# A matrix-memory attention and soft mixture of experts on one core: the second row split moves to GpSimd, head means and unit 1 are reordered, and so are the stages behind the attention

## The edit

Five things are done. `split_rows(1)` is issued on GpSimd, after `residual(3)` of batch 1, and no longer on VectorE. The head means of batches 1 and 5 to 7 stand at other places of VectorE's order (batch 1 inside the loop, 5 to 7 all in batch 2), and GpSimd's `centre(1)` and `centre(7)` with them. On TensorE the scores of unit 1 stand ahead of the first state and factor. From batch 2 on GpSimd's residual additions wait for VectorE's sum of an earlier batch. Behind the attention the order on each engine is another: the logits of batch 0 one step earlier, one slot stage ahead of the last transposes, and the post-processing of the last batches at other steps.

```diff
--- before.py
+++ after.py
@@ -486,13 +486,28 @@
                 pool.tensor_tensor(SS[:, b, 6], SS[:, b, 4], neghalf[:, 0:NC], ALU.pow).then_inc(l_rs, 1)
 
 
+            def split_rows(g):
+
+                pool.wait_ge(row_step, 8 * g + 8)
+                ns = 2 * NS * g
+                pool.tensor_copy(MHL[:, g, 0], NM[0:GH, g]).then_inc(split, 1)
+                pool.tensor_copy(GHL[:, g, 0], G[0:GH, g]).then_inc(split, 1)
+                pool.wait_ge(split, ns + 2)
+                pool.tensor_tensor(RES[:, 0], NM[0:GH, g], MHL[:, g, 0], ALU.subtract).then_inc(res_step, 1)
+                pool.tensor_tensor(RES[:, 1], G[0:GH, g], GHL[:, g, 0], ALU.subtract).then_inc(res_step, 1)
+                pool.wait_ge(res_step, 2 * g + 2)
+                pool.tensor_copy(MHL[:, g, 1], RES[:, 0]).then_inc(split, 1)
+                pool.tensor_copy(GHL[:, g, 1], RES[:, 1]).then_inc(split, 1)
+                pool.wait_ge(split, ns + 4)
+                pool.tensor_tensor(MHL[:, g, 2], RES[:, 0], MHL[:, g, 1], ALU.subtract).then_inc(split, 1)
+                pool.tensor_tensor(GHL[:, g, 2], RES[:, 1], GHL[:, g, 1], ALU.subtract).then_inc(split, 1)
+
             ev(0)
-            centre(1)
             ev(1)
-
             pool.wait_ge(q_sb, NT)
             pool.wait_ge(vec_in, 16 * NVEC)
             recon_weight()
+            centre(1)
             centre(2)
             for b in range(NB):
                 pool.wait_ge(s_ps, NC * b + NC)
@@ -503,22 +518,24 @@
                         centre(3)
                     residual(2 * b + 1)
                     if b == 1:
+                        split_rows(1)
                         centre(4)
                 if b == 2:
                     centre(5)
                     residual(4)
+                    residual(5)
                     head_rs(0)
                     ev(4)
-                    residual(5)
+                    pool.wait_ge(x1_sb, 1)
                     centre(6)
+                    centre(7)
                 if b >= 3:
                     head_rs(b - 2)
                     if b + 2 < NB:
                         ev(b + 2)
                     lnrs(b - 3)
-                    if b == 4:
-                        centre(7)
                     if b < 5:
+                        pool.wait_ge(x1_sb, b - 1)
                         residual(b + 3)
                 if 4 <= b < NB - 1:
                     norm(b - 4)
@@ -531,17 +548,17 @@
 
             head_rs(NB - 2)
             norm(NB - 5)
-            head_rs(NB - 1)
-            dnorm(0)
             lnrs(NB - 3)
             norm(NB - 4)
+            dnorm(0)
             dnorm(1)
+            head_rs(NB - 1)
             lnrs(NB - 2)
+            dnorm(2)
             norm(NB - 3)
-            dnorm(2)
-            lnrs(NB - 1)
             norm(NB - 2)
             dnorm(3)
+            lnrs(NB - 1)
             dnorm(4)
             norm(NB - 1)
             for b in range(5, NB - 1):
@@ -719,14 +736,17 @@
                     edt(k - 3)
                 if 2 <= k <= NB + 1:
                     ecb(k - 2)
+                if k == 1:
+                    lsb(0)
+                if k == NB - 1:
+                    slot(k - 5)
                 if k < NB:
                     xnt(k)
-                if k == 0:
-                    heads(NB - 1, 0)
-                    heads(NB - 1, 1)
-                if 5 <= k:
+                if k <= 1:
+                    heads(NB - 1, k)
+                if 5 <= k and k != NB - 1:
                     slot(k - 5)
-                if 1 <= k <= NB:
+                if 2 <= k <= NB:
                     lsb(k - 1)
                 if k == 1:
                     sqn(NB - 4)
@@ -1069,12 +1089,13 @@
             gates(6)
             gates(7)
             args(1, 0)
+            args(1, 1)
+            scores(1)
             state(0)
             factor(0)
-            args(1, 1)
             for v in range(NT):
                 b, c = divmod(v, NC)
-                if v + 1 < NT:
+                if 1 <= v < NT - 1:
                     scores(v + 1)
                 if v == 4:
                     rows_transposes(1)
@@ -1099,14 +1120,17 @@
                     p_edT(k - 4) if k < NB + 3 else p_edT_last()
                 if 3 <= k <= NB + 2:
                     p_ecT(k - 3)
+                if k == NB - 1:
+                    p_slot(k - 5)
                 if k < NB:
                     p_xnT(k)
+                if k <= 1:
+                    recon(NB - 1, k)
                 if k == 0:
-                    recon(NB - 1, 0)
-                    recon(NB - 1, 1)
-                if 5 <= k:
+                    p_l(0)
+                if 5 <= k and k != NB - 1:
                     p_slot(k - 5) if k < NB + 4 else p_slot_last()
-                if 1 <= k <= NB:
+                if 2 <= k <= NB:
                     p_l(k - 1)
                 if 2 <= k <= NB + 1:
                     p_lT(k - 2)
@@ -1309,7 +1333,6 @@
             split_rows(0)
             token_cols(0)
             head_means(0)
-            head_means(1)
 
             def qf(b):
                 dve.wait_ge(f_ps, b + 1)
@@ -1444,24 +1467,26 @@
             for b in range(NB):
                 cmul(NC * b)
                 if b == 0:
+                    head_means(1)
                     gate_rows_a(1)
-                    qf(0)
-                    head_means(2)
                 if b == 1:
                     gate_rows_b(1)
                 if b == 2:
-                    split_rows(1)
+                    head_means(5)
                 if b >= 3:
                     post_b(b - 3)
                 if b >= 4:
                     lnorm(b - 4)
                 cmul(NC * b + 1)
                 if b == 0:
+                    qf(0)
+                    head_means(2)
                     head_means(3)
                 if b == 1:
                     gate_rows_c(1)
                 if b == 2:
                     token_cols(1)
+                    head_means(6)
                 if b >= 2:
                     post_a(b - 2)
                 if b >= 3:
@@ -1472,15 +1497,12 @@
                     unit_mu()
                 if b == 1:
                     head_means(4)
-                    head_means(5)
-                if 2 <= b < 4:
-                    head_means(b + 4)
+                if b == 2:
+                    head_means(7)
             post_a(NB - 2)
             post_b(NB - 3)
             lnorm(NB - 4)
-            post_a(NB - 1)
             lstats(NB - 3)
-            post_b(NB - 2)
             for k in range(1, NB + 5):
                 if 4 <= k <= NB + 2:
                     edc(k - 4)
@@ -1490,21 +1512,26 @@
                     dnorm_last()
                 if 3 <= k <= NB + 2:
                     ecT(k - 3)
+                if k == 3:
+                    post_a(NB - 1)
+                if k == 4:
+                    lnorm(NB - 3)
+                if k == 5:
+                    lnorm(NB - 2)
+                if k == 6:
+                    lstats(NB - 1)
                 if 2 <= k <= NB + 1:
                     colmax(k - 2)
+                if k == 6:
+                    lnorm(NB - 1)
                 if k <= NB:
                     rowmax(k - 1)
-                if k == 2:
+                if k == 1:
+                    post_b(NB - 2)
+                if k == 4:
                     lstats(NB - 2)
-                if k == 3:
+                if k == 5:
                     post_b(NB - 1)
-                    lnorm(NB - 3)
-                if k == 4:
-                    lnorm(NB - 2)
-                if k == 5:
-                    lstats(NB - 1)
-                if k == 6:
-                    lnorm(NB - 1)
             edc_last()
             slot_last()
             dve.wait_ge(ec_sb, NT)
```

## What the kernel has to compute

```python
# block 1: q = layernorm(x), k = v = ctx
itilde = gate_in @ Wi + bi;  ftilde = gate_in @ Wf + bf        # gate_in = [q, k, v]
csum   = cumsum(log_sigmoid(ftilde))
Dt     = tril(csum_i - csum_j) + itilde_j;  max_d = max_j Dt
C      = (qh @ kh.T) * exp(Dt - max_d) / TAU
H      = C @ vh / (max(|sum_j C|, exp(-max_d)) + 1e-6)
x1     = x + headnorm(H) * gn_w + gn_b
# block 2: xn = layernorm(layernorm(x1)) * gamma + beta
logits   = l2norm(xn) * scale @ l2norm(mu)          # 256 tokens x 256 slots per batch
dispatch = softmax(logits, tokens);  combine = softmax(logits, slots)
slot_in  = dispatch.T @ xn
out      = x1 + combine @ (gelu(slot_in @ w1 + b1) @ w2 + b2)
```

## Baseline

| what | before |
|---|---|
| median of 3 runs | 182.72 us (182.2 to 183.21) |
| the profiled execution's own time | 182.44 us |
| its span | 180.7 us |
| TensorE busy | 160.3 us (89%) |
| VectorE busy | 140.4 us (78%) |
| ScalarE busy | 96.7 us (53%) |
| GpSimd busy | 88.8 us (49%) |
| shares of the chain that ended last | TensorE 41%, VectorE 37%, issue 7%, ScalarE 4%, GpSimd 3% |
| granted TensorE clock, mean | 0.991 |

### Its profile

The page is one execution under the profiler, slowest core; times in us unless marked ns, Lnnn a source line. Parts: engine busy times, 40 slices in busy tenths (PEclk is TensorE's granted clock), DMA queues, the critical chain, the costliest instruction groups (busy, mean ns, idle before and its releaser), DMA issues.

```text
span 180.7 us, 4468 instructions
## 1 busy us (share of the span) xinstructions
PE 160.3 (89%) x1651; PEld 118.1 (65%) x1651; DVE 140.4 (78%) x352; ACT 96.7 (53%) x247; POOL 88.8 (49%) x126
## 2 busy tenths in 40 slices
PE   6978999898977996999999967899799998699992
PEld 2455576565755673767678945789688887376681
DVE  6669999799999899999999987967825842455642
ACT  8736852546642653566676469788848862400000
POOL 5554358498454975599595981761424500000000
PEclk9999999999999997899999999999999999999999
DMA  4899590000110000000000900000000000003324
GB/s 128 248 293 351 128 201 19 1 10 4 30 35 11 3 6 7 0 5 4 4 0 12 224 4 0 4 0 0 0 0 4 2 0 4 0 0 119 117 83 150
DMA packets 14101, 9.97 MB, mean 55 GB/s; under 512 B 5480, under 2 KB 14064, under 8 KB 14080
## 3 DMA queue, kind: packets, MB, share of 16 engines
q1 hardware_dynamic: 14080, 9.69, 19.7%
HBM read 7.39 MB, written 2.10 MB: 53 GB/s over the span
## 4 chain that ended last, share of the span: by engine, by line
PE 41%; DVE 37%; issue 7%; ACT 4%; POOL 3%; SPq 3%; DMA 2%; ACTq 0%; DVEq 0%; POOLq 0%
PE PS L1149 8%; PE PS L1030 7%; DVE D L1328 5%; PE PS L1137 4%; PE PS L982 4%; DVE W L1328 4%; DVE NRM L1358 3%; DVE QKT L1394 3%; DMA X<-in_x 2%; PE PS L1120 2%; DVE VM L1181 2%; DVE ST L1371 2%; POOL SM L475 2%; DVE QKT L1387 2%; DVE VM L1186 2%
## 5 line engine op out<-in xcount | busy, mean ns | idle before, releaser
L475 POOL TENSOR_TENSOR SM<-SM,neghalf 128x16 f32<-128x16 f32 x8 | 23.5, 2935 | 11.9 <-DVE SM L1350 11.9
L982 PE MATMUL PS<-MU,QKT 128*128 128x256 f32 x64 | 15.3, 381 | 0.7 <-ACT QKT L665 0.6
L613 ACT ACTIVATE W<-PS 128x512 f32<-128x512 f32 x16 | 9.6, 598 | 11.5 <-PE PS L856 11.1
L613 ACT ACTIVATE D<-PS 128x512 f32<-128x512 f32 x16 | 9.5, 596 | 10.9 <-PE PS L856 7.4
L891 PE MATMUL PS<-QKT 32*128 32x128 f32 x256 | 11.8, 298 | 3.9 <-DVE D L1328 2.5
L1149 PE MATMUL PS<-QKT,VE 128*128 128x256 f32 x64 | 14.6, 384 | 0.0
L891 PEld LDWEIGHTS PS<-QKT 32*128 32x128 f32 x256 | 8.6, 185 | 8.5 <-DVE D L1328 4.9
L377 POOL TENSOR_TENSOR VE<-C,VM 128x248 f32<-128x248 f32 x16 | 10.2, 657 | 7.8 <-DVE VM L1191 5.4
L1149 PEld LDWEIGHTS PS<-QKT,VE 128*128 128x128 f32 x64 | 11.9, 190 | 2.7 <-DVE QKT L1525 1.2
L982 PEld LDWEIGHTS PS<-MU,QKT 128*128 128x128 f32 x64 | 11.8, 190 | 2.6 <-issue 1.1
L1535 DVE SCALAR_TENSOR_TENSOR QKT<-PS,RCI,Q 128x256 f32<-128x256 f32 x16 | 7.0, 479 | 7.9 <-PE PS L1149 7.9
(11 more groups left out here) (188 smaller groups left out, 436.1 us busy)
## 6 DMA issues: line engine op xcount, KB each, us to landing
X<-in_x SPq DMA_DIRECT2D x8, 256.0 KB, 4.1
C<-in_ctx SPq DMA_DIRECT2D x16, 128.0 KB, 3.8
W<-in_L_ffn_w SPq DMA_DIRECT2D x4, 512.0 KB, 7.4
out<-QKT SPq DMA_DIRECT2D x7, 256.0 KB, 2.1
MROW<-MHL SPq DMA_DIRECT2D x18, 4.0 KB
MU<-in_L_ffn_mu SPq DMA_DIRECT2D x1, 256.0 KB, 5.9
GROW<-GHL SPq DMA_DIRECT2D x16, 6.0 KB
B2R<-in_L_ffn_b SPq DMA_DIRECT2D x16, 16.0 KB, 1.7
```

The source lines that it names most:

```text
L475: pool.tensor_tensor(SM[:, u, 4], SM[:, u, 3], neghalf[:], ALU.pow).then_inc(gn_rs, 1)
L613: act.activation(DEC[b % 2][:, c, half:H:2, :], PS[:, arg_bank(v, half), :].rearrange("p (h i) -> p h i", h=HPC), ACT.Exp).then_inc(dec_sb, 1)
L982: mm = pe.matmul(PS[:, 1, c * ES:(c + 1) * ES], XNT[:, b % 2, k, c * P:(c + 1) * P], MU[:, k], start=(k == 0), stop=(k == DC - 1))
```

## On the chip

Run time went down by 3.5%.

| what | before | after |
|---|---|---|
| median | 182.46 us (181.94 to 183.21, 4 runs) | 176.20 us (175.75 to 176.55, 4 runs) |
| ratio, 95% interval | | 0.9648 [0.9621, 0.9675] |
| span of the profiled execution | 180.7 us | 174.2 us |
| TensorE busy | 160.3 us | 159.7 us |
| VectorE busy | 140.4 us | 139.5 us |

The change makes the kernel 6.3 us faster, where 4.2 us were predicted. The work on TensorE is the same (160.3 and 159.7 us busy), so its idle time fell.

What follows compares the result with a forecast made beforehand. VectorE, busy 61.5 of 64 us, was taken to bound the attention loop, with TensorE close; behind it nothing was full. 182.7 - 2.9 (loop) - 1.3 (behind) = 178.5 us, range 175.5 to 181.3 us.

Steps and rivals of the forecast that it cites:

- 2.9 us from the loop: Attention loop: 4.06 us for the split, plus 0.5 for less stretching, minus 0.5 for GpSimd's stretching, minus 1.2 for TensorE.
- 1.3 us from behind it: Behind the loop: earlier batch 0 logits, slot 2 filling a 1.0 us wait, half of a 2.1 us wait, less some.
- The split off VectorE's path: Attention loop: moving the second split to GpSimd takes 4.06 us of VectorE from between two decay products.
- The stretch term: Attention loop: the split's operations on GpSimd will stretch some VectorE work, costing 0.5 us.
- the prediction's bound of 6.9 us: GpSimd, batch 1: the split's eight operations of 256 elements come to at most about 6.9 us, where it has room.
- The waits for the sum: Loop: GpSimd's residual additions wait until VectorE's sum is done, so less stretching, worth 0.5 us.
- TensorE's share in the loop: Attention loop: TensorE, with 5 us of room, takes back 1.2 us of the gain.
- nothing is full: From 97 to 118 us, behind the loop: TensorE has 16.9 of 21 us and waits for short chains through the other engines.
- half of TensorE's 2.1 us for GpSimd's normalization: Behind the loop: half of the 2.1 us that TensorE waits for GpSimd's normalization is taken back.
- The last tokens: Behind the loop: slot 2 stands before the last transposes and fills their wait of 1.0 us.
- The way to the other side: Behind the loop: the late last head factor delays the third normalization and last batches, split contention takes the rest: 184 us; slower 0.06.

## Looking back

### Why the prediction was right in total, and wrong in where

The kernel went from 182.5 to 176.2 us (ratio 0.9648 [0.9621, 0.9675]), and the main cause is the new order of the stages behind the attention loop: put alone into the old kernel it gave 177.6 us (0.9724 [0.9683, 0.9765]). The loop part alone (the split on GpSimd, the moved head means, the earlier scores of unit 1 and the waits for the sum) gave 181.4 us (0.9941 [0.9912, 0.9969]). The prediction named 178.5 us with 2.9 us from the loop and 1.3 us from behind it; measured were 1.1 and 5.0 us. That the total came within 2.3 us is partly luck, as the two errors had opposite signs: the predicted 2.9 us with the measured 5.0 would have given 174.8 us, below the range of 175.5 to 181.3 us.

**The split off VectorE's path.** The prediction took the 4.06 us of the second split, which stood between two decay products, as the gain, less 0.5 us for the work that GpSimd would stretch. The 4.06 us did go from there, but from unit 2 to unit 15 (a unit is one tile of one batch, with one decay product each) VectorE was busy for 53.44 us, against 53.57 us before: other operations took longer. Three gate rows of batches 4 to 7 stand between the products of units 2 and 3, which were 3.07 us apart before and are 5.09 us apart after, since they now run while GpSimd adds and scales. VectorE's rows, before

```profile
41.27 0.48 DVE L1223 SCALAR_TENSOR_TENSOR RES<-GT,JNK 32x256 f32<-32x256 f32 x1
41.79 0.68 DVE L1227 TENSOR_TENSOR_SCAN RES<-ones,RES 32x256 f32<-32x256 f32 x1
42.50 0.66 DVE L1230 TENSOR_TENSOR G<-GT,RES 32x256 f32<-32x256 f32 x1
...
44.93 1.18 DVE L1238 TENSOR_SCALAR NM<-M 32x256 f32<-32x256 f32 x1
```

and after

```profile
40.51 1.55 DVE L1247 SCALAR_TENSOR_TENSOR RES<-GT,JNK 32x256 f32<-32x256 f32 x1
42.10 0.99 DVE L1251 TENSOR_TENSOR_SCAN RES<-ones,RES 32x256 f32<-32x256 f32 x1
43.12 1.31 DVE L1254 TENSOR_TENSOR G<-GT,RES 32x256 f32<-32x256 f32 x1
...
46.20 0.28 DVE L1262 TENSOR_SCALAR NM<-M 32x256 f32<-32x256 f32 x1
...
53.03 0.73 DVE L1205 TENSOR_REDUCE VM<-C 128x8 f32<-128x256 f32 x2
53.80 2.15 DVE L1210 SCALAR_TENSOR_TENSOR VM<-C,VM 128x8 f32<-128x8 f32 x2
```

with GpSimd's rows beside them, after:

```profile
40.52 1.26 POOL L436 TENSOR_TENSOR X<-X,GNB 128x512 f32<-128x512 f32 x1
41.74 0.80 POOL L469 TENSOR_TENSOR EK<-C,TT 128x256 f32<-128x256 f32 x1
42.51 3.06 POOL L436 TENSOR_TENSOR X<-X,GNB 128x512 f32<-128x512 f32 x2
...
53.37 2.48 POOL L436 TENSOR_TENSOR X<-X,GNB 128x512 f32<-128x512 f32 x2
```

These three gate rows cost 2.02 us more, and the second step of the head mean of batch 6 went from 0.24 to 2.15 us, 1.91 us more: together 3.9 us. The other differences nearly cancel. The normalizations of four batches grew from 4.2 to 5.5 us, while the sums and the products ahead of them fell by 1.6 us and the negation above from 1.18 to 0.28 us, as GpSimd no longer adds beside it. The stretch term was mis-sized, 0.5 us for about 4. And it wasn't the split on GpSimd that stretched the gate rows, as they are as long (1.55 us for the first) with the split back on VectorE; most likely it was the moved head means and the centring behind them, which shifted GpSimd's additions onto them, but no run moved those alone. GpSimd itself took 4.3 us for the eight operations (46.88 to 51.15 us), under the prediction's bound of 6.9 us. So the price of the split depends on its company: from its first cast to VectorE's next work 4.15 us with GpSimd at work beside a part of it before, 2.56 us where GpSimd stood still. Put back on VectorE in the changed kernel, it cost 0.7 us by the medians (176.9 against 176.2 us), with intervals that overlap. The 1.1 us that the loop part did give are 0.2 us in the loop, and ahead of it 0.8 to 0.9 us between the head mean of batch 0 and unit 2.

The Trainium skill has this mechanism, in "SBUF — State Buffer", section "Who interferes with whom": a VectorE instruction with two inputs in SBUF contends with a GpSimd instruction that reads SBUF, one with at most one such input, outside the two-port modes, doesn't, and a reduction never does. This trace agrees: beside GpSimd's additions the reduction took 0.73 us as ever, the mean's second step with two SBUF inputs 2.15 instead of 0.24 us, and the decay product, which has one input in PSUM, 1.21 to 1.23 us in every batch.

**The waits for the sum.** The prediction gave them 0.5 us. The sum of batch 0 did fall from 1.65 to 0.69 us, but with the waits taken out it was short too (0.97 us), and the loop took the same time (55.12 against 55.11 us), so in the traces the term is zero.

**TensorE's share in the loop.** It was to take back 1.2 us as the next limit. It was never reached, because VectorE stayed full (61.5 of 63.6 us, TensorE 57.8); the term had nothing to act on.

**Behind the loop.** The step that failed is "nothing is full". In the stretch from 97 to 118 us before, VectorE was busy for 18.49 of 21 us and held 12.6 us of the chain that leads to the first slot stage (GpSimd 3.9, ScalarE 1.9 us), while TensorE was idle for 4.1 us. Its program had `post_a` of the last batch and `post_b` of the batch before it ahead of its first row maximum, and `lstats`, `post_b` and `lnorm` of the last batches ahead of the first stages that release the slot matmuls. The new order puts them later, nearer to their first readers. The row maximum of batch 0 on VectorE, before

```profile
106.46 0.68 DVE L1399 TENSOR_REDUCE SS<-QKT 128x2 f32<-128x512 f32 x1
```

and after

```profile
103.40 0.68 DVE L1422 TENSOR_REDUCE SS<-QKT 128x2 f32<-128x512 f32 x1
```

comes 2.1 us earlier counted from the last decay product (11.11 to 9.02 us), and the first slot stage 4.5 us earlier (23.80 to 19.34 us). The 2.1 us are the two pieces that no longer stand ahead of it: before, `post_a` took VectorE 0.72 us there and `post_b` 1.35 us. The prediction stopped at the last releaser: it took half of TensorE's 2.1 us for GpSimd's normalization, though GpSimd itself waited for VectorE's reciprocal, from 94 to 150 us before 12.0 us in five waits:

```profile
POOL QKT L529 <- DVE DR L1408: 12.0, 5, 4.3
```

With the old order of VectorE and GpSimd behind the loop restored, the kernel took 182.6 us, as if nothing had been changed; with the old order of TensorE and ScalarE 178.0 us. So VectorE's and GpSimd's order carries 4.2 of 5.5 us in the traces, and on top of it the early logits give 0.4 and the early slot 2 0.9 us. VectorE's order was not changed without GpSimd's, so how the 4.2 us divide is not shown; that VectorE's is the larger part is argued from the chain above, and from GpSimd's 4.28 us of idle time ahead of its first normalization before.

**The last tokens.** The term for the slot stage ahead of the last transposes, 1.0 us, was right in size: the pipeline from the first slot stage to the experts takes 30.03 us instead of 31.10, and the wait is gone. With TensorE's and ScalarE's old order put back it took 30.96 us, and a wait of 0.7 us for the last tokens returned.

**The way to the other side.** The prediction's worst case was that the last head factor, behind two normalizations on GpSimd, would delay the third one. It did no harm. It runs from 112.26 to 115.32 us and the next normalization on GpSimd starts at 116.39 us, for which TensorE waited 0.2 us.

### What to carry to other kernels

Where a tight loop hands over to a pipeline, look for the engine that is in front there, by its own window, and follow each wait of the big engine back past its last releaser; work whose first reader comes late, standing early in that engine's order, is what to move. The idle time of the big engine in that window gives the size of what reordering can win with no work removed: here TensorE was idle for 4.10 us from the last decay product to the first slot stage and for 0.43 us after, and the stretch became 4.46 us shorter. It is no strict bound, as TensorE's busy time there fell too, from 18.50 to 17.67 us. Work taken off VectorE and given to GpSimd loses what GpSimd then holds up on VectorE; here that was operations with two inputs in SBUF, and also the negation with one (1.18 instead of 0.28 us). Price it from both engines' timelines laid on each other, not from its own rows.

### What the runs showed of the hardware

The same eight VectorE operations of 32x256 took 2.56 us with GpSimd waiting and 4.15 us with GpSimd at work beside a part of them. A pair of two-input operations of 8 elements took 2.15 us instead of 0.24 beside two additions of GpSimd that took 2.48 us together. The pair started at 53.80 us, behind the start of the first addition (53.37 us), and ended at 55.95 us, 0.1 us behind the end of the second (55.85 us). So the delay looks like what is left of GpSimd's instructions, and not like a multiple of the held ones' own time.

The granted clock of TensorE fell to 0.50, its lower level of 1.2 GHz, in some runs and not in others. With the split back on VectorE it did so in these windows (TensorE's busy time is the first figure behind the width, its clock the third from the end):

```profile
58.00:60.00 2.00, 0.88 (x7) 0.39 (x6) 1.93 (x8) 1.47 (x4) 1.78 (x1) 1.00 0.04 12
60.00:62.00 2.00, 1.20 (x18) 0.65 (x18) 1.57 (x2) 0.00 (x0) 1.72 (x2) 0.91 0.03 6
62.00:64.00 2.00, 2.00 (x20) 1.32 (x20) 1.97 (x3) 0.86 (x2) 0.93 (x2) 0.50 0.03 6
```

TensorE had been half idle ahead of it (busy for 0.88 and 1.20 of 2 us). VectorE then waited 0.73 us for scores. The kernel before had such a stretch too (0.50 from 70 to 72 us, after TensorE had been busy for 0.65 of the 2 us ahead of it) and VectorE did not wait there, so in this loop, which VectorE bounds, the lower clock cost nothing there and under a microsecond in the other run. Outside this stretch and its edges the clock of the kernel before was at its upper level, 2.4 GHz.
